# The x1 rows for layer two laid four partitions apart, one copy for the sums of layer one

**Trace summary.** One profiled execution on the slowest core, in us unless ns is written; L12 is line 12 of the kernel. 1 busy time (PEld: TensorE's weight loads), 2 busy tenths in 40 slices (PEclk: granted clock), 3 DMA queues, 4 the chain that ended last, 5 costly groups with the idle time before them and its releaser, 6 DMA issues.

```text
span 2173.2 us, 27356 instructions
## 1 busy us (share of the span) xinstructions
PE 2056.6 (95%) x6876; PEld 1295.0 (60%) x6876; DVE 2043.7 (94%) x914; ACT 1695.9 (78%) x5007; POOL 1507.8 (69%) x835
## 2 busy tenths in 40 slices
PE   4899999999999999999999999999999999999998
PEld 1465666666666666666666665666666666666654
DVE  2799999999999999999999999999999999999991
ACT  1688788888788788788888887788888888888882
POOL 4577777677777677677777777777767777777330
PEclk9999999999999999999999999999999999999999
DMA  5788787788788788788778788788778778778760
GB/s 175 184 219 204 189 216 204 194 216 207 194 207 209 196 204 222 194 198 217 198 193 224 201 195 205 199 193 227 199 193 219 202 195 221 202 193 215 204 129 0
DMA packets 124160, 426.92 MB, mean 196 GB/s; under 512 B 25601, under 2 KB 25985, under 8 KB 115826
## 3 DMA queue, kind: packets, MB, share of 16 engines
q1 hardware_dynamic: 92562, 322.24, 55.4%
q0 software_dynamic: 31584, 104.51, 22.5%
HBM read 195.97 MB, written 12.60 MB: 96 GB/s over the span
## 4 chain that ended last, share of the span: by engine, by line
PE 60%; POOL 26%; issue 7%; DMA 3%; ACT 2%; DVE 1%; SPq 1%; POOLq 0%; ACTq 0%; DVEq 0%
PE ps L678 49%; POOL z_low L336 13%; PE ps L659 10%; POOL gathered L302 9%; POOL zs L328 2%; POOL gates L316 1%; DMA gathered<-in_table,row_no 1%; ACT ps L550 1%; ACT z_high L585 1%; DVE z L490 1%; PE ps L767 1%; DVE z_low L451 0%; DMA x_arr<-x 0%; SPq L227 0%; DMA rot<-field_rows 0%
## 5 line engine op out<-in xcount | busy, mean ns | idle before, releaser
L585 ACT ACTIVATE z_high<-z 128x2048 fp32r<-128x2048 f32 x320 | 606.6, 1911 | 133.3 <-DVE z L490 131.7
L302 POOL DMA_INDIRECT gathered<-in_table,row_no x256 | 584.5, 2283 | 65.8 <-issue 61.1
L336 POOL TENSOR_TENSOR z_low<-z,z_high 128x2048 fp32r<-128x2048 f32 x128 | 591.1, 4618 | 56.2 <-PE ps L678 36.1
L550 ACT ACTIVATE ps<-ps,b_sb 128x64 f32<-128x64 f32 x2048 | 596.8, 319 | 9.0 <-PE ps L678 8.9
L490 DVE TENSOR_TENSOR z<-x_arr,rot 128x2048 f32<-128x2048 f32 x256 | 580.1, 2287 | 21.8 <-DMA x_arr<-x 19.9
L490 DVE TENSOR_TENSOR z<-x_arr,rot_ps 128x2048 f32<-128x2048 f32 x256 | 573.0, 2278 | 3.0 <-ACT rot_ps L599 1.8
L678 PE MATMUL ps<-z_high,w_high 128*128 128x512 f32 x1280 | 487.0, 461 | 69.1 <-POOL z_low L336 69.1
L451 DVE TENSOR_TENSOR z_low<-z,z_high 128x2048 fp32r<-128x2048 f32 x192 | 476.9, 2484 | 28.9 <-ACT z_high L585 28.9
L550 ACT ACTIVATION_READ_ACCUMULATOR ps<-ps,b_sb 128x1 f32 x2048 | 493.8, 241 | 0.0
L659 PE MATMUL ps<-z,w_sb 128*128 128x512 f32 x1024 | 464.5, 597 | 6.4 <-ACT ps L550 4.4
L678 PE MATMUL ps<-z,w_sb 128*128 128x512 f32 x1024 | 463.0, 595 | 3.7 <-DVE z L490 3.7
(11 more groups left out here) (53 smaller groups left out, 1237.8 us busy)
## 6 DMA issues: line engine op xcount, KB each, us to landing
rot<-field_rows SPq DMA_DIRECT2D x256, 512.0 KB, 6.2
x_arr<-x SPq DMA_DIRECT2D x128, 512.0 KB, 8.0
x_arr<-x SPq DMA_DIRECT2D x256, 256.0 KB, 6.2
zs<-z POOLq DMA_DIRECT2D x64, 1024.0 KB, 12.0
fields<-field_rows SPq DMA_DIRECT2D x63, 512.0 KB, 10.0
leftover<-field_rows SPq DMA_DIRECT2D x64, 256.0 KB, 3.6
z_parts<-leftover POOLq DMA_DIRECT2D x64, 256.0 KB, 3.6
field_rows<-gathered POOLq DMA_DIRECT2D x62, 128.0 KB, 4.4
```

The lines of the kernel that those rows point to most:

```text
L302: pool.indirect_dma_start(gathered[:, j * D:(j + 1) * D], None, table, bass.IndirectOffsetOnAxis(ap=row_no[:, part, n:n + 1], axis=0)).the ...
L336: pool.tensor_tensor(z2_low[:, LOW_SLOT[p], :, :], z[:, SLOT2[p], :, :], z2_high[:, HIGH_SLOT[p], :, :].bitcast(F32), op=ALU.subtract).the ...
L550: last = act.activation(ps[rows, half, at:at + D], ps[rows, half, at:at + D], ACT.Relu, bias=bias[rows, :], accum_out=sums[rows, e:e + 1])
L585: act.activation(z2_high[:, HIGH_SLOT[p], :, :], z[:, SLOT2[p], :, :], ACT.Copy).then_inc(high_ready, 1)
```

**Timings so far.**

- time before, median of 3: 2172.46 us (2170.96 to 2172.71)
- profiled execution, own time: 2174.89 us
- its span in the trace: 2173.2 us
- granted TensorE clock, mean: 0.994 of full speed
- TensorE busy: 2056.6 us, 95%
- VectorE busy: 2043.7 us, 94%
- ScalarE busy: 1695.9 us, 78%
- GpSimd busy: 1507.8 us, 69%
- DMA mean rate over the span: 196 GB/s

**Task.**

```python
def _cin_layer(h, h0, W, b):
    Wr = W.reshape(W.shape[0], h.shape[1], h0.shape[1])
    x = jnp.einsum('bhd,bmd,ohm->bod', h, h0, Wr) + b[None, :, None]
    return jax.nn.relu(x)
h0 = inputs                                  # (1024, 32, 64)
x1 = _cin_layer(h0, h0, W1, b1)              # 128 rows
next_hidden = x1[:, :64]
direct1 = x1[:, 64:]
direct2 = _cin_layer(next_hidden, h0, W2, b2)
z = jnp.sum(jnp.concatenate([direct1, direct2], axis=1), axis=-1)   # (1024, 192)
...
h = jnp.concatenate([z, dense_ctx], axis=1)  # (1024, 208)
h = jnp.maximum(h @ W_top1 + b_top1, 0.0)    # 512
h = jnp.maximum(h @ W_top2 + b_top2, 0.0)    # 256
y = h @ W_top3                               # 1
```

**Patch.** Output row o of layer one, which is hidden row or summed row, is put on another partition: hidden row 32u + i, with u 0 or 1, lies on partition 4i + u, and the summed rows lie on partitions 4i + 2 and 4i + 3. The sources of the spreading loads are then every fourth partition, with the same bytes and the same destinations. ScalarE copies the sums of all 128 rows into `feat_b` in one instruction, hidden rows too. After the last of these copies the dense features are loaded over partitions 0, 4, ..., 60 of `feat_b`, so that the memset and the load at the start are gone; the tower's weights for the other hidden rows' partitions are zero.

```diff
--- before.py
+++ after.py
@@ -144,7 +144,7 @@
         w1_here, w2_here, dense_here, top_here = sem("w1_here"), sem("w2_here"), sem("dense_here"), sem("top_here")
         w1_ready, w5h_ready, w5_ready = sem("w1_ready"), sem("w5h_ready"), sem("w5_ready")
         w2h_ready, w2m_ready, w2_ready = sem("w2h_ready"), sem("w2m_ready"), sem("w2_ready")
-        feat_zero, ids_summed = sem("feat_zero"), sem("ids_summed")
+        ids_summed = sem("ids_summed")
         row_ready = sem("row_ready")
         rows_here = sem("rows_here")
         stored0, stored = sem("stored0"), sem("stored")
@@ -182,8 +182,8 @@
 
         def repeated(u, first, count):
 
-            at = 64 * u + first
-            return x1[at:at + count, :].unsqueeze(1).to_broadcast([count, REPS, N])
+            at = 4 * first + u
+            return x1[at:at + 4 * count - 3:4, :].unsqueeze(1).to_broadcast([count, REPS, N])
 
 
         @block.sync
@@ -198,8 +198,6 @@
             sp.dma_start(b2_sb[:], b2).then_inc(w1_here, 16)
             sp.dma_start(w2_all, w2).then_inc(w2_here, 16)
 
-            sp.wait_ge(feat_zero, 1)
-            sp.dma_start(feat_b[0:DENSE, :], dense).then_inc(dense_here, 16)
             for dst, src in ((wt3_sb, wt3), (bt1_sb, bt1), (bt2_sb, bt2)):
                 sp.dma_start(dst[:], src).then_inc(dense_here, 16)
 
@@ -277,6 +275,9 @@
             sp.wait_ge(z2_ready, PAIRS2 * (CH - 1))
             for dst, src in ((wt1a_sb, wt1a), (wt1b_sb, wt1b), (wt2_sb, wt2)):
                 sp.dma_start(dst, src).then_inc(top_here, 16)
+
+            sp.wait_ge(kept1, CH)
+            sp.dma_start(feat_b[0:4 * DENSE:4, :], dense).then_inc(dense_here, 16)
             sp.wait_ge(y_ready, 2)
             sp.dma_start(y, y_sb).then_inc(y_stored, 16)
             sp.wait_ge(y_stored, 16)
@@ -284,7 +285,6 @@
 
         @block.gpsimd
         def _(pool):
-            pool.memset(feat_b[:], 0.0).then_inc(feat_zero, 1)
             pool.wait_ge(ids_here, 32)
 
             pool.tensor_tensor(ids_sb[:], ids_sb[:], base_sb, op=ALU.add).then_inc(ids_summed, 1)
@@ -556,17 +556,14 @@
 
                 act.wait_ge(x1_ready, 2 * i + k + 1)
                 if exists(i, k, 1):
-                    act.wait_ge(kept1, 2 * (2 * i + k))
+                    act.wait_ge(kept1, 2 * i + k)
                 relu_sums(ps1, b1_sb, sums1, slice(0, P), 0, EX // 2)
 
             def sum1_end(i, k):
 
                 relu_sums(ps1, b1_sb, sums1, slice(0, P), EX // 2, EX).then_inc(sum1_done, 1)
                 act.wait_ge(sum1_done, 2 * i + k + 1)
-                for first in (32, 96):
-                    rows = slice(first, first + 32)
-                    act.activation(feat_b[rows, bass.ds((2 * i + k) * EX, EX)], sums1[rows, :],
-                                   ACT.Copy).then_inc(kept1, 1)
+                act.activation(feat_b[:, bass.ds((2 * i + k) * EX, EX)], sums1[:], ACT.Copy).then_inc(kept1, 1)
 
             def sum2(i, k):
 
@@ -619,7 +616,7 @@
 
             high16(0, 0)
             relu1(0, 0)
-            act.wait_ge(dense_here, 64)
+            act.wait_ge(dense_here, 48)
             sum1_begin(0, 0)
             sum1_end(0, 0)
             phase(0, 0)
@@ -752,7 +749,7 @@
             pe.wait_ge(dense_here, 64)
             for half in range(2):
                 cols = slice(half * HALF, (half + 1) * HALF)
-                pe.wait_ge(kept1, 2 * CH)
+                pe.wait_ge(kept1, CH)
                 pe.wait_ge(kept2, CH - 1 if half == 0 else CH)
                 for m in range(4):
                     if half:
@@ -790,7 +787,7 @@
     out["dense"] = np.ascontiguousarray(
         a["dense_ctx"].reshape(2, 2, GROUPS, JG, DENSE).transpose(4, 2, 0, 1, 3).reshape(DENSE, B))
 
-    rows1 = np.r_[0:32, 64:96, 32:64, 96:128]
+    rows1 = np.arange(O).reshape(4, F0).T.reshape(O)
     w1 = a["L0_rec_W1"][rows1].reshape(O, F0, F0)
     t, i, k = np.ix_(np.arange(4), np.arange(F0), np.arange(REPS))
     one, other = i + 0 * t + 0 * k, (i + 4 * t + k) % F0
@@ -812,8 +809,10 @@
     out["b1"], out["b2"] = a["L0_rec_b1"][rows1].reshape(P, 1), a["L0_rec_b2"].reshape(P, 1)
     wt1 = a["W_top1"]
     out["wt1a"] = np.ascontiguousarray(wt1[HID:HID + O])
-    gap = np.zeros((32, TOP1), np.float32)
-    out["wt1b"] = np.concatenate([wt1[HID + O:], gap[DENSE:], wt1[0:32], gap, wt1[32:HID]])
+    out["wt1b"] = np.zeros((O, TOP1), np.float32)
+    out["wt1b"][0:4 * DENSE:4] = wt1[HID + O:]
+    for v in range(2):
+        out["wt1b"][2 + v::4] = wt1[F0 * v:F0 * (v + 1)]
     out["bt1"] = np.ascontiguousarray(a["b_top1"].reshape(4, P).T)
     out["wt2"] = np.ascontiguousarray(a["W_top2"].reshape(4, P, TOP2).transpose(1, 0, 2))
     out["bt2"] = np.ascontiguousarray(a["b_top2"].reshape(2, P).T)
```

**Forecast.** TensorE in a ring with GpSimd was taken to bound the 64 steps at 32.3 us each, untouched by the change. Savings of 2 and 2.3 us in the start's two waits, 4.3 us, gave 2168.2 us, range 2163.5 to 2173.

**After the run.** The kernel needs nearly the same time, 0.48% less.

The changed kernel takes 2163.03 us (median of 5 runs, 2162.29 to 2163.59) where the kernel before takes 2172.71 us (median of 5, 2170.96 to 2176.39): ratio 0.9952, 95% interval 0.9937 to 0.9966. The gain is 9.7 us by the medians and 10.4 us by the ratio (0.0048 of 2172.71), with an interval of 7.4 to 13.7 us. The times after lie within 1.3 us, those before within 5.4 us.

What follows compares the result with a forecast made beforehand.

Steps and rivals of the forecast that it cites:

- the sum of the start: Start, spreads of x1: 2 us back from the wait for the first product, 2.3 from the third's, 4.3 us in all.
- the premise that the steps hardly change: 64 steps of 32.3 us: copies of layer one's sums and spreading of x1 lie outside the TensorE and GpSimd ring.
- What bounds the steps: Steady stretch: TensorE sets the pace in a ring with GpSimd, 32.3 us a step, 64 times.
- A ring of TensorE and GpSimd: Each step: 11.1 us from TensorE's hand-over through GpSimd's gate, summing transfer, gathers and subtraction, then 21.2 us of matmuls.
- Where the gain lies: Start: spreads of x1 move 2 MB in 17.2 us, 122 GB/s, limited by narrow source partitions; four apart nears 196 GB/s.
- Its size: Start: 4.3 us expected, at most 6.5 us, the sum of ScalarE's 2.83 us wait and TensorE's 3.65 us wait.
- the first wait: Start: ScalarE waits 2.83 us for the first product, behind two spreads of 512 KB; 2 us expected back.
- Hardly on the steps: Steps: the change can act on the start and hardly on the 64 steps, since the spreading is outside their ring.
- The new copy, and the memset and dense load at the start taken away, worth nothing: ScalarE's merged copy saves 213 ns a step, about 14 us busy, beside the ring; memset overlapped loading ids: no gain.
- The way to a longer time: Steps: sources on all partitions disturb GpSimd's gathers or subtraction, 0.1 us a step, 6.4 us, giving 2175 us; slower: chance 0.09.

**Why the prediction was wrong.**

Forecast were 2168.2 us, 2163.5 to 2173, and measured were 2163.03, below the range, against a kernel before at 2172.71: a gain of 9.7 us where 4.3 was expected. The direction and the main place of the gain were right. Two steps failed: the sum of the start, which was too small and had no term for TensorE's clock, and the premise that the steps hardly change.

The change's gain comes from the place of the rows that the spreading transfers read (the DMAs within SBUF that repeat the hidden rows of x1 for layer two): with the new copies and the late dense load alone, and the rows where they were, the kernel took 2169.63 us against 2170.12 for the kernel before on the same chip, ratio 0.9994 (0.9984 to 1.0004). With rows four partitions apart it takes 2163.03 us for 2172.71. Most of that comes from the spreads of one chunk of 64: with the first chunk alone read four apart the kernel took 2163.45 us (ratio 0.9971, 0.9958 to 0.9983, to before on the same chip, 6.3 us); with all chunks but the first, 2168.40 us (ratio 0.9989, about 2.4 us). The two sum to 8.7 us, beside the 10.4 us that the ratio gives the whole change, within its interval of 7.4 to 13.7. The start's part shows in every trace. From the start of x1's activation to the second summing transfer on GpSimd's queue it is 53.3 to 55.1 us in the three traces with the first chunk's sources adjacent and no added matmuls, and 47.7 and 47.5 us in the two with these sources four apart.

- **What bounds the steps: right.** A ring of TensorE and GpSimd (each waits for the other once a step), 32.3 us a step, was said to be untouched. Both traces have 32.2 to 32.4 us from the third step to the 60th, but for three steps of about 33.8 us in the kernel before.
- **Where the gain lies: right for the larger part.** The start was named, with the narrow block of source partitions as the limit of 122 GB/s, and a rate nearer the whole span's mean of 196 GB/s was expected. After the change the same 2 MB took 10.15 us instead of 17.2, 207 GB/s, as 2.097 MB over 10.15 us.
- **Its size: wrong, and this is the larger miss.** The sum took 2 us of the first wait (ScalarE's 2.83 us for the first product) and 2.3 us of the second (TensorE's 3.65 us for the third), 4.3 us in all, and called the 6.5 us of both the most that could come back. Both waits went: the third product's matmuls started 6.28 us earlier, 0.38 of it because x1 itself was there sooner, so 5.9 us come from the transfers. And 6.5 us was no bound, since it counted waits only and put the clock at nothing. During the 3.65 us of waiting TensorE's granted clock fell, to 0.50 of full speed in the window from 70 to 75 us, its 1.2 GHz level, and the next eight matmuls took 6.41 us; in the changed kernel, without the wait, they took 3.43 us at the full clock, another 2.98 us. Then about 1.5 us go back: TensorE now waits for GpSimd's subtraction within the first chunk already, and its next stretch up to the second chunk's products takes 17.1 us (71.46 to 88.58) for 15.6 (80.72 to 96.29). 6.28 + 2.98 - 1.5 = 7.7, which is the 7.7 us by which the second summing transfer came earlier. The clock's net part is smaller than 2.98 us, since the changed kernel had a half-clock stretch of its own earlier, on the first eight matmuls behind x1: 6.55 us for 5.19, a loss of 1.36 us that the 6.28 already contain. That the fall of the clock is due to the wait is read from the traces; no run shows it by itself. A kernel with the old transfers and the new copy had the third product's eight matmuls at 3.54 us as well, as its half clock came before the wait, and filling the wait with four matmuls, which began when the clock had fallen, moved the median by a ratio of 0.9989 (0.9977 to 1.0001), which shows nothing for sure.
- **"Hardly on the steps": wrong.** The spreads of x1 do not hold up VectorE in the steps, so they were taken to cost nothing there. But other transfers share the DMA engines with them. The stores of gathered rows landed after 4.4 us before and 2.4 after, and GpSimd, which waited 52.0 us in 28 waits for them before, waits for them no more (its waits for gathered rows grew from 42.6 to 58.6 us). It mostly has about 2.9 us to spare ahead of its hand-over to TensorE; where the waits for gathered rows and stores used that up, the step took about 33.8 us in place of 32.3. The profiled run before had three long steps and the changed kernel none; the five profiled kernels with adjacent sources in the steps, before among them, had 3, 7, 1, 0 and 1, the two with sources four apart in the steps none, and the one with sources two apart none. Of the twelve, GpSimd was late in eight: in seven it had waited 2.50 to 3.64 us for stores, and in one not for stores at all but 5.82 us for gathered rows. The other four each follow a late one. In these GpSimd was in time, and TensorE, which had waited 2.3 to 2.4 us for GpSimd in place of about 1.05, ran its next 48 matmuls in 14.4 to 14.6 us for 13.04, as its granted clock fell to half for some 3 us. Behind the other four late steps it waited as long and its clock stayed full. By runs the whole part of the steps is 2.4 us, with an interval of 0.2 to 4.3. That late landings cause the long steps is read from traces; no run took the stores' wait away by itself.
- **The new copy, and the memset and dense load at the start taken away, worth nothing: right as far as the runs can tell.** 2169.63 against 2170.12 us; the interval allows 3.5 us of gain at most.
- **The way to a longer time did not come.** It was that sources on all partitions disturb the gathers or the subtraction in the ring by 0.1 us a step. No step grew; a gather keeps its mean, 2293 ns for 2283, and so does GpSimd's subtraction, 4621 ns for 4618.
- **Why four apart reads faster stays partly open.** The Trainium skill, SBUF — State Buffer, section "Door 1: The DMA port swizzle", says that a partition's number picks one of 16 ports, by which DMAs reach SBUF, by its bits 2 to 4 and 6, so that 32 partitions side by side reach 8 ports and 16 side by side 4; rows four apart over all 128 reach 16. The direction agrees for the spreads of 32 rows, which landed after 6.6 us in the steps instead of 8.0. Those of 16 rows landed after 7.4 instead of 6.2 us, but they were also issued sooner behind the others, and the hardware queue as a whole spent less time on the same bytes, 49.1% for 55.4%. By that map rows two apart over 64 partitions reach 8 ports, no more than 32 adjacent ones. A run with rows two apart agrees in the steps, 8.0 us to landing; in the start it does not, with 6.99 us from the first issue to the first product, between 8.96 with adjacent rows and 4.80 with rows four apart. The whole kernel took 2164.96 us that way, ratio 0.9971 (0.9960 to 0.9981).

**What to carry to other kernels.**

Where a transfer repeats few rows of SBUF over many partitions, try the source rows spread over all partitions: here the same 2 MB took 10.15 us for 17.2. Look at such transfers twice, in the start, where nothing hides them, and in the steps, where they slow other transfers whose landing an engine on the path waits for. And when a wait of TensorE goes, look at its granted clock on the work around it, before and after, and do not count the wait alone: here the eight matmuls behind the wait took 3.43 us for 6.41, and the eight at the start of the stretch 6.55 for 5.19.

**What was not expected of the hardware.**

- The place of one transfer's source rows shows in others: the stores of gathered rows (128 KB) landed after 4.4 us with adjacent spread sources in the steps, 2.4 us with sources four apart, and 2.6 us with sources two apart.
- SyncE's queue was held 10.45 us in issuing four spreads of 256 KB whose sources lay side by side, and 4.80 us with the sources four apart.
- One late step can cost twice: in four of eight cases the step behind it was long too, with 48 matmuls at 14.4 to 14.6 us for 13.04, as TensorE's clock fell to half behind its longer wait.
- The start differs from run to run: of three traces with adjacent sources for the first chunk and no fillers, the third product's eight matmuls took 6.41, 6.48 and 3.54 us, as TensorE's half clock fell there or on earlier work.
